# A two-layer attention, feed-forward and mixture-of-experts kernel: attention's preparation cut up and moved

**Trace summary.** How to read it: one execution, slowest core, us unless ns; L and a number is a source line. 1 busy time by engine, 2 the same in 40 slices (tenths; PEclk the granted TensorE clock), 3 DMA queues, 4 the chain that set the end, 5 groups by cost and what they waited for, 6 DMA issues and landing times.

```text
span 1233.0 us, 28513 instructions
## 1 busy us (share of the span) xinstructions
PE 1028.2 (83%) x9367; PEld 743.8 (60%) x9428; DVE 889.2 (72%) x2037; ACT 579.4 (47%) x1083; POOL 669.4 (54%) x584
## 2 busy tenths in 40 slices
PE   6678888768878876788888664699999999999996
PEld 2345555544444442455555453588888888888885
DVE  4877888776999878688886787366666666666663
ACT  1456665547888963666655440222333223322331
POOL 4257777766667553577776600245454454445453
PEclk6789999989999996999999865699999999999998
DMA  9011111204111100111112185222222323223220
GB/s 310 3 35 36 35 36 35 74 18 139 46 59 52 35 35 1 35 53 53 53 64 76 52 260 171 70 40 44 43 45 43 50 43 51 40 47 49 45 41 17
DMA packets 55965, 74.99 MB, mean 61 GB/s; under 512 B 11154, under 2 KB 44308, under 8 KB 55764
## 3 DMA queue, kind: packets, MB, share of 16 engines
q1 hardware_dynamic: 38420, 46.13, 11.8%
q0 software_dynamic: 15168, 19.50, 9.7%
q10 hardware_dynamic: 2304, 8.39, 2.1%
HBM read 48.69 MB, written 27.13 MB: 61 GB/s over the span
## 4 chain that ended last, share of the span: by engine, by line
PE 51%; DVE 25%; POOL 9%; issue 5%; ACT 5%; DMA 3%; SPq 0%; POOLq 0%; another core or an unknown queue 0%; ACTq 0%; DVEq 0%
PE ps L780 17%; PE ps L794 16%; DVE WE L1113 5%; POOL area L1643 2%; POOL WE L1612 2%; PE ps L494 2%; DVE area L1188 2%; DVE WE L1096 2%; PE ps L562 2%; PE ps L768 1%; DVE WE L1350 1%; PE ps L545 1%; PE ps L547 1%; PE ps L546 1%; DVE WE L1128 1%
## 5 line engine op out<-in xcount | busy, mean ns | idle before, releaser
L1003 ACT ACTIVATE X<-ps,b1t 128x256 f32<-128x256 f32 x312 | 131.0, 471 | 334.5 <-PE ps L780 334.5
L1753 POOL DMA_INDIRECT out<-area x78 | 129.4, 1659 | 206.6 <-DMA out<-area 118.7
L780 PE MATMUL ps<-area,WE 128*128 128x256 f16 x1872 | 217.1, 276 | 5.2 <-DVE area L1495 3.4
L794 PE MATMUL ps<-WE,X 128*128 x1872 | 210.6, 273 | 0.0
L780 PEld LDWEIGHTS ps<-area,WE 128*128 x1872 | 183.8, 99 | 35.3 <-issue 10.5
L794 PEld LDWEIGHTS ps<-WE,X 128*128 128x128 f16 x1872 | 181.6, 98 | 20.3
L1643 POOL TENSOR_TENSOR area<-WE,area 128x512 f16<-128x512 f32 (+1 forms) x112 | 135.4, 1210 | 85.6 <-ACT WE L860 83.8
L857 ACT ACTIVATE area<-ps 128x512 f16<-128x512 f32 (+1 forms) x160 | 96.1, 601 | 104.0 <-remote 67.9
L1745 POOL DMA_INDIRECT area<-rows,area x82 | 83.7, 1021 | 94.5 <-DVE area L1531 59.4
L1113 DVE TENSOR_REDUCE WE<-ps 128x8 bf16<-128x616 f32 x128 | 101.3, 797 | 37.4 <-PE ps L494 36.8
L562 PE MATMUL ps<-WE,area 128*128 128x51 f16 (+1 forms) x1920 | 76.9, 187 | 43.9 <-DVE area L1188 19.2
(11 more groups left out here) (226 smaller groups left out, 1955.0 us busy)
## 6 DMA issues: line engine op xcount, KB each, us to landing
area<-ew SPq DMA_DIRECT2D x24, 512.0 KB, 3.9
WE<-late ACTq DMA_DIRECT2D x16, 512.0 KB, 6.4
WE<-ew SPq DMA_DIRECT2D x8, 512.0 KB, 5.3
late<-WE SPq DMA_DIRECT2D x8, 512.0 KB, 3.0
late<-area SPq DMA_DIRECT2D x8, 512.0 KB, 2.8
out<-X SPq DMA_DIRECT2D x8, 512.0 KB, 4.7
rows<-area SPq DMA_DIRECT2D x8, 512.0 KB, 4.5
X<-x SPq DMA_DIRECT2D x3, 1024.0 KB, 12.1
```

Source lines behind the costliest of these rows:

```text
L780: last = T.matmul(ps[:, H1 + q, (m % 2) * ST:(m % 2 + 1) * ST], lw, xsT[:, par, w, c, :], start=n == 0, stop=n == 5)
L794: last = T.matmul(ps[:, YB2[s_], 0:D], hid[:, par, w, m * ST + s_ * P:m * ST + (s_ + 1) * P], rw, start=n == 0, stop=n == 3 * MC - 1)
L1003: last = A.activation(gel[:, q, v * ST:(v + 1) * ST], ps[:, 1 + q, v * ST:(v + 1) * ST], ACT.Gelu, bias=b1t[:, bass.ds(e * MC + 2 * q + v, ...
L1753: G.indirect_dma_start(out, bass.IndirectOffsetOnAxis(ap=scatter_now[:, par, s_:s_ + 1], axis=0), yb[:, par, s_, :], None, bounds_check=B ...
```

**Starting point.**

- median of 3 runs: 1230.99 us (1230.06 to 1234.47)
- profiled execution: its time; the span of its trace: 1234.9 us; 1233.0 us
- granted TensorE clock, mean: 0.923 of full speed
- PE, PEld busy: 1028.2 us (83%), 743.8 us (60%)
- DVE, ACT, POOL busy: 889.2 us (72%), 579.4 us (47%), 669.4 us (54%)

**Task.**

```
x = x + tanh(g_xattn[0]) * attention(layernorm(x), ctx, Wq, Wk, Wv, Wo, bo)       # x: 4 x 1024 x 256, ctx: 4 x 77 x 256, 16 heads
x = x + tanh(g_ffn[0])   * bitlinear(gelu(bitlinear(layernorm(x), w1, b1)), w2, b2)
x = x + tanh(g_xattn[1]) * attention(layernorm(x), ctx, Wq, bq, Wk, bk, Wv, bv, Wo, bo)
x = x + tanh(g_ffn[1])   * experts(x)      # logits = x @ Wr.T; softmax, top 2 of 8, renormalized

def bitlinear(x, w, b):                    # xn = rmsnorm(x); rows in 127 steps, weights in -1, 0, 1
    return activation_quant(rmsnorm(x)) @ weight_quant(w).T + b
def experts(x):
    for e in range(8):
        out += (gelu(x @ W1[e].T + b1[e]) @ W2[e].T + b2[e]) * w_e
```

**Patch.** In both layers only batch 0's keys and values are finished ahead of the first group. The masked keys of batches 1 to 3 are made on ScalarE (high halves) and GpSimd (low halves) in groups 0 to 4, their masked values in groups 0, 3 and 5. Layer 1's keys, the values of batches 0 to 2, its weights' split, and the first group's norm and queries move ahead of, and between, the last steps of the feed-forward layer. The first context loads are reordered: two tables that are needed late come after the attention weights. In the feed-forward layer a lag grows from 1 to 2, one small operation per tile moves from VectorE to GpSimd, and the first tile's preparation starts before the attention's last projection. In the router ScalarE makes the high halves instead of VectorE, with two buffers for the normalized rows; `ladder` gets a place of its own and is loaded early, and the weights are fetched back from SyncE's queue instead of ScalarE's.

```diff
+LAGS = {"small": 1, "multiple": 2, "transpose": 3, "evacuate": 3, "project": 4, "add": 4}
 
...
+        SELECT_AT, SELB = (0, 0, 3, 5), (2, 6)
...
@@ -394,10 +419,16 @@
                 sp.dma_start(rout[:, g * GT:(g + 1) * GT, 0:2 * D], xr[:, g % 2].bitcast(U16)).then_inc(sem(("rows_even", "rows_odd")[g % 2]), 16)
                 if g == 1:
                     store_x(NG - 1)
+                    sp.dma_start(ladder, count.bitcast(F16).rearrange("p (n i) -> p n i", i=PC)).then_inc(sem("ladder_in"), 16)
+                    sp.wait_ge(sem("late_out_even"), 16 * 2 * LATE)
+                    sp.wait_ge(sem("late_out_odd"), 16 * 2 * LATE)
+                if g >= 1:
+                    fetch(g - 1)
+            for n in range(NG - 1, 4 * LATE):
+                fetch(n)
             sp.wait_ge(sem("gates_ready"), 1)
             sp.dma_start(rout[:, :, 2 * D:], gates.rearrange("p t e -> p (t e)").bitcast(U16).rearrange("p (t e) -> p t e", t=NT)).then_inc(sem("gates_out"), 16)
             sp.wait_ge(sem("x_out"), 16 * NG)
-            sp.dma_start(ladder, count.bitcast(F16).rearrange("p (n i) -> p n i", i=PC)).then_inc(sem("ladder_in"), 16)
             sp.wait_ge(sem("onehot_used"), NPC + 2)
...
-                pe.wait_ge(sem("c_in"), 96)
-                pe.wait_ge(sem("vlo_ready"), B * (l + 1))
                 xh, xl, q0, q1, mxs, mt = query_jobs(l, 0, 0, 0, first=True)
-                xh()
-                xl()
-                pe.wait_ge(sem("wsplit"), 2 * (l + 1))
-                q0()
-                q1()
-                select_values(l)
+                if l == 0:
+                    keys(0)
+                    context_values(0, 0)
+                    context_values(0, 1)
+                    pe.wait_ge(sem("c_in"), 64)
+                    xh()
+                    xl()
+                    pe.wait_ge(sem("wsplit"), 1)
+                    q0()
+                    q1()
+                    context_values(0, 2)
+                context_values(l, 3)
+                select_values(l, 0)
                 pe.wait_ge(sem("kb0_ready"), l + 1)
                 for job in (*mxs, mt):
                     job()
-                pe.wait_ge(sem("kb_ready"), 3 * (l + 1))
-                pe.wait_ge(sem("v_ready"), KC * B * (l + 1))
+                pe.wait_ge(sem("vlo_ready"), B * (l + 1))
+                pe.wait_ge(sem("wsplit"), 2 * (l + 1))
+                pe.wait_ge(sem("ind_in"), 32)
                 scores(l, 0, 0, 0, 0)
                 scores(l, 0, 0, 0, 1)
                 for b in range(B):
                     batch(l, b, first=b == 0, last=b == B - 1)
-                for job in out_jobs(l, NG - 1):
-                    job()
...
+                c_hi, c_lo, p0, p1 = out_jobs(l, NG - 1)
+                c_hi()
+                if l == 0:
+                    xq_t(0, 0)
+                    pe.wait_ge(sem("wq_ready"), 2)
+                    pe.wait_ge(sem("fb_in"), 32)
+                    first_bias(0, 0)
+                c_lo()
+                p0()
+                p1()
             TQ, YB = 6, (7, 0)
...
                     batch(b, first=b == 0, last=b == B - 1)
-                for n in range(LAGS["project"]):
-                    behind(NT + n, TB + n)
+                xh, xl, q0, q1, *_ = query_jobs(1, 0, 0, 0)
+                pe.wait_ge(sem("gl_ready"), NT - 1)
+                keys(1)
+                behind(NT, TB)
+                context_values(1, 0)
+                pe.wait_ge(sem("gl_ready"), NT)
+                xh()
+                xl()
+                behind(NT + 1, TB + 1)
+                context_values(1, 1)
+                pe.wait_ge(sem("wsplit"), 3)
+                q0()
+                q1()
+                behind(NT + 2, TB + 2)
+                context_values(1, 2)
+                behind(NT + 3, TB + 3)
+                assert LAGS["project"] == 4
...
+            def more_keys(l, i, n):
+
+                if i == 0 and n == 0:
+                    act.wait_ge(sem("kb0_ready"), l + 1)
+                if i > 2 or n >= HG:
+                    return
+                b0, b1 = (1, 2) if i == 0 else (2, B)
+                for g in range(KC) if i == 0 else (i - 1,):
+                    last = A.mul(KB[:, b0:b1, 0, g, n * NK:(n + 1) * NK],
+                                 KTs[l][:, 0, g, b0 * NK:b1 * NK].rearrange("p (b k) -> p b k", k=NK), maskk[:, n:n + 1])
+                if n == HG - 1 and i != 1:
+                    last.then_inc(sem("kbhi_ready"), b1 - b0)
...
+                    more_keys(l, i, n)
...
             def attention(l):
-                prep(l)
-                act.wait_ge(sem("bq_ready"), l + 1)
                 g0 = NG * l
-                x_hi(g0)
-                q_hi(g0, 0, 0)
-                q_hi(g0, 0, 1)
-                late_keys()
+                if l == 0:
+                    exp_table()
+                    keys_hi(0)
+                    values_hi(0, 0)
+                    values_hi(0, 1)
+                    act.wait_ge(sem("c_in"), 64)
+                    A.activation(gsc[:, 2:4], gsr[:, 2:4], ACT.Tanh).then_inc(sem("tanh"), 1)
+                    A.activation(gsc[:, 4:6], gsr[:, 0:2], ACT.Tanh).then_inc(sem("tanh"), 1)
+                    weights_hi(0)
+                    x_hi(0)
+                    act.wait_ge(sem("bq_ready"), 1)
+                    q_hi(0, 0, 0)
+                    q_hi(0, 0, 1)
+                    values_hi(0, 2)
+                values_hi(l, 3)
                 m_t(g0, 0)
                 for b in range(B):
                     batch(l, b, first=b == 0, last=b == B - 1)
+                for q in range(LP + 1):
+                    if q < LP:
+                        late_hi(NG * (l + 1) - 1, 0, q)
...
 
             def router():
 
-                act.wait_ge(sem("late_out_even"), 16 * 2 * LATE)
-                act.wait_ge(sem("late_out_odd"), 16 * 2 * LATE)
-
-                def fetch(n):
-                    cols = slice(n % 4 * 2 * M, (n % 4 + 1) * 2 * M)
-                    act.dma_start(WE[:, E - LATE + n // 4, cols], lated[n // 4, :, cols]).then_inc(sem("late_loaded"), 16)
-                for g in range(NG):
+                def row_hi(g):
+                    act.wait_ge(sem("rxn_ready"), g + 1)
+                    after(act, ("rows_even", "rows_odd")[g % 2], 16 * (g // 2))
+                    after(act, "rT_ps", 2 * (g - 1))
+                    A.copy(xr[:, g % 2, :, 0:D], rxns[g % 2]).then_inc(sem("rhi_ready"), 1)
+
+                def rows_t(g):
+                    if g == 1:
+                        act.wait_ge(sem("late_out_even"), 16 * 2 * LATE)
+                        act.wait_ge(sem("late_out_odd"), 16 * 2 * LATE)
                     for a in range(2):
                         act.wait_ge(sem("rT_ps"), 2 * g + a + 1)
                         A.copy(xrT[g % 2][:, a], ps[:, RT[g % 2] + a, :].bitcast(F16).rearrange("p (c n) -> p c n", c=KC)).then_inc(sem("rT_ready"), 1)
-                    if g == 1:
-                        act.wait_ge(sem("att_out"), 4 * NG)
-                    if g:
-                        fetch(g - 1)
-                for n in range(NG - 1, 4 * LATE):
-                    fetch(n)
+                for g in range(2, NG):
+                    row_hi(g)
+                    rows_t(g - 2)
+                rows_t(NG - 2)
+                rows_t(NG - 1)
                 act.wait_ge(sem("tops_ready"), 1)
                 A.activation(wts[:, 0, :], wts[:, 0, :], ACT.Exp).then_inc(sem("exp_ready"), 1)
                 A.activation(warm[:], mhalf[:, 0:1], ACT.Gelu)
...
                 dve.wait_ge(sem("rxn_ready"), g + 1)
-                after(dve, ("rows_even", "rows_odd")[par], 16 * (g // 2))
-                after(dve, "rT_ps", 2 * (g - 1))
-                V_.tensor_copy(xr[:, par, :, 0:D], rxn).then_inc(sem("rhi_ready"), 1)
                 dve.wait_ge(sem("rhi_ready"), g + 1)
                 V_.tensor_tensor(xr[:, par, :, D:], rxn, xr[:, par, :, 0:D], ALU.subtract).then_inc(sem("rlo_ready"), 1)
...
             def attention(l):
-                V_.memset(one1, 1.0).then_inc(sem("one_set"), 1)
                 if l == 0:
+                    query_bias(0)
                     dve.wait_ge(sem("x_in"), 16)
-                norm_stats(NG * l, 0)
-                norm(NG * l, 0)
-                prep(l)
+                    norm_stats(0, 0)
+                    keys_lo(0)
+                    norm(0, 0)
+                    values_lo(0, 0)
+                    values_lo(0, 1)
+                    dve.wait_ge(sem("c_in"), 64)
+                    first_keys(0)
+                    weights_lo(0, 0)
+                    x_lo(0)
+                    weights_lo(0, 1)
+                    q_lo(0, 0, 0)
+                    q_lo(0, 0, 1)
+                    values_lo(0, 2)
+                else:
+                    dve.wait_ge(sem("ffn_out"), NT)
+                    first_keys(1)
+                values_lo(l, 3)
```

(126 more changed lines are left out.)

347 lines of the change are left out of this document (189 added, 158 removed).

**Effect.** New time over old: 1.0236, so slower.

The changed kernel takes 1261.06 us (median; 1260.35 to 1263.6) against 1232.51 us of the kernel before, measured again beside it: a ratio of 1.0236 (95% interval 1.0212 to 1.0259). It is slower by 28.5 us.

A forecast was written before the change was run, and what follows sets the result against it. Ahead of either attention and in the dispatch, a serial chain of short work and waits was taken to bound the kernel, not a full engine. 20 + 9 + 10 + 6 + 2 - 6 = 41 us; 1231 - 41 = 1190 us, between 1172 and 1212.

The forecast's parts named there:

- the price of the deferred work: In the attention's groups: deferred keys on ScalarE, the rest on VectorE and GpSimd, charged 3 us per layer, 6 us in all.
- strongest counter-case: Interleaved jobs hold in-order queues of drain and groups, 3.5 us in each of eight groups: 1232 or 1242 us; slower 0.03.
- Layer 0's start: Ahead of layer 0's attention: half the masked keys, three quarters of masked values, two value products leave the chain, some 9 us.
- layer 1's start: Ahead of layer 1's attention: keys, weights and queries go into the feed-forward drain; 14 us in place of 34.5, gaining 20 us.
- The early load of the dispatch's table: In the dispatch: 6.64 us load and 4.06 us idle time both go, 10 us, unless row lists then meet the fetched weights.
- The stretch of the last group and the feed-forward layer: Feed-forward steps 2 us; its earlier start, together with the router's high halves on ScalarE, 6 us.

**Why the prediction was wrong.**

It foretold 1190 us, 41 us faster, and the kernel became 28.5 us slower. The main cause is the masked values of batches 1 to 3, moved from the preparation into the attention's groups 0, 3 and 5. With these alone made at the first group's start, and all else of the change kept, the kernel took 1230.4 us, the same as before (a ratio of 0.9982, 0.9962 to 1.0001); that is 30.7 us back, more than the whole loss.

1. The step that failed is the price of the deferred work: 6 us, 3 per layer, for masked keys on ScalarE and the rest on VectorE and GpSimd. No row that it names gives this figure. The first seven groups of the two layers grew by 65.2 us (+36.8 and +28.4), 38.3 of them in groups 3 and 5 of the two layers, which rose from 26.4 to between 34.3 and 37.8 us, and 15.5 in the two groups 0. The four products and four casts of one batch had taken 1.6 us from the first of one batch to the first of the next in the preparation. That VectorE was busy for 21.7 of such a group's 26.4 us did not make the rest free: the queries' low halves, the eight maxima and the norm follow each other on it, and what stands ahead of them shifts them all.

2. Three things add up in such a group, as the trace of layer 1's group 5 shows. VectorE waits 2.39 us for TensorE's selection, where the wait at this point was 1.03 us. The eight instructions take 4.05 us instead of 1.6, since two casts run into GpSimd's work (1.11 and 1.75 us in place of 0.17 and 0.21). And the softmax's low halves, shifted, meet GpSimd too: 2.32 and 1.64 us in place of 0.68. Together 8.0 us, the growth of the group. Behind the late queries TensorE stood for 4.24 us, with scores of the present group issued behind the product that waited. Two runs price parts of this, and their gains overlap, since both shorten that stop: with the masked values one slot later, behind the queries' low halves, the kernel took 1250.1 us (11.0 us less); with the casts written ahead and the products left in the groups, 1244.0 us (17.1 us less).

3. The prediction's strongest counter-case, interleaved jobs that hold the in-order queues of the groups (1232 us, or 1242 us if the fetches delayed the gates too), had part of the mechanism: the place in VectorE's order cost 11.0 us. It did not name GpSimd holding VectorE. Its 3.5 us in each of eight groups was too small for the groups it hit, 6.9 to 11.4 us in six of them, and nearly nothing came in groups 1 and 2, which got only keys (+0.1 to +1.8 us). A slower kernel got 3 chances in 100, and an equal one 3, far too few, given that the trace before shows VectorE 82% busy in the groups 3 and 5 that got the work.

4. The gains were there, and in part only lent. Layer 0's start fell by 12.8 us (9 foretold) and layer 1's by 13.7 us (20 foretold). But group 0, to which some of that work went, grew by 6.9 and 8.7 us, so that start and group 0 together won some 6 and 5 us. With both the masked keys and the masked values put back to the front, the kernel took 1226.7 us, only 0.5% faster than before: layer 0's start and group 0 together were 6.4 us shorter than before, the drain, layer 1's start and its group 0 together 3.1 us. Against that, groups 1 to 6 of layer 0 stayed 9.2 us and those of layer 1 4.2 us longer than before in that run, though neither masked keys nor masked values were left in them. So part of the groups' 65.2 us seems to come from neither deferral, and its cause stays open.

5. The early load of the dispatch's table was to bring 10 us, the load and the idle time behind it. From the last logits to the first one-hot matmul it brought 4.0 (22.8 to 18.8 us): VectorE's own work on the ranks, which had run under the load, had ended at 753.83 us and the load at 753.70, so only the 4.06 us of idle time behind both could go. Last group, router and dispatch together fell by 9.0 us, the experts' stretch by 6.0 us, which was not foretold. The stretch of the last group and the feed-forward layer, foretold to gain, rose by 2.7 us; a scaling of weights on VectorE was held longer by GpSimd there, as told below. No run took these apart.

6. The deferred masked keys were the rival cause. With these alone at the front the kernel took 1254.9 us, 6.2 us less; the two groups 0 fell by 6.0 and 5.2 us and the starts grew by 0.9 and 1.0; with the masked values at the front already, putting them back brought 3.7 us. Why they cost 5 to 6 us in a group 0 that also holds masked values, and less else, stays open. So does the growth by 3.4 us of layer 0's groups 4 and 6, which got no masked values.

**What to carry to other kernels.**

Before work is moved out of a serial start into a pipeline of groups, look whether its engine has slack at that slot: at the order on the engine inside one group, and at what other engines issue behind the work that it delays, not only at the busy share. Count start and first group together before calling a shorter start a gain. The small copies on VectorE were cheap here only where GpSimd did not hold it (0.17 to 0.21 us, else up to 1.90): if such copies write constants, write them once, outside the loop.

**What the hardware showed that was not expected.**

A cast of 24 numbers per partition took between 0.20 and 1.90 us. Of the changed kernel's 32 small casts 14 took 0.17 to 0.21 us; the other 18, of 0.84 us and more, all end 0.03 to 0.08 us after the end of an instruction of GpSimd. In the changed kernel's timeline of GpSimd, these two stand beside the casts of 660.35 (1.11 us, to 661.46) and 661.83 (1.75 us, to 663.58):

```profile
660.26 1.16 POOL L1827 TENSOR_TENSOR area<-WE,area 128x512 f16<-128x512 f32 x1 [1.38 <-ACT WE L949]
661.38 2.12 POOL L1800 TENSOR_TENSOR area<-WE,area 128x1024 f16<-128x1024 f32 x1
```

They end at 661.42 and 663.50. The products with the mask, which read PSUM and one tensor of SBUF, kept their 0.55 us right beside. The softmax halves, with two inputs in SBUF, were held as well: that of 669.58 took 2.32 us where 0.68 is its length alone, and 28 of the 30 that took longer than 0.9 us end 0.54 to 0.56 us after the end of an instruction of GpSimd. The wait is inside the instruction's own duration and shows as busy time, not as idle time. The groups by line show how much it is, over the whole span; first before, then after (times executed, busy us, mean ns, idle us ahead and its releaser; the products, the casts, the softmax halves, and last a scaling of weights during the feed-forward layer):

```profile
L1078 DVE TENSOR_TENSOR WE<-ps,k 128x384 f16<-128x384 f32 (+1 forms) x32 | 12.5, 398 | 0.0
...
L1081 DVE CAST WE<-k 128x24 f16<-128x24 f32 (+1 forms) x32 | 5.9, 185 | 0.0
...
L1188 DVE TENSOR_TENSOR area<-WE,area 128x512 f16<-128x512 f32 (+1 forms) x48 | 55.8, 1162 | 6.0 <-ACT WE L860 5.9
...
L1373 DVE TENSOR_SCALAR area<-area 128x1024 f32<-128x1024 f32 x16 | 15.6, 977 | 0.6
```

```profile
L1211 DVE TENSOR_TENSOR WE<-ps,k 128x384 f16<-128x384 f32 (+1 forms) x32 | 12.8, 402 | 18.2 <-PE ps L475 18.2
...
L1214 DVE CAST WE<-k 128x24 f16<-128x24 f32 (+1 forms) x32 | 25.9, 809 | 0.0
...
L1320 DVE TENSOR_TENSOR area<-WE,area 128x512 f16<-128x512 f32 (+1 forms) x48 | 66.4, 1384 | 5.2 <-ACT WE L949 5.0
...
L1537 DVE TENSOR_SCALAR area<-area 128x1024 f32<-128x1024 f32 x16 | 30.7, 1918 | 0.6
```

The same instructions in the same number: the casts hold VectorE for 20.0 us more, the softmax halves for 10.6 us more, the scaling of weights for 15.1 us more, and the products for 0.3. That is more than the 31.6 us by which VectorE's busy time grew, since other work left VectorE. No line of the waits names GpSimd for the casts, the softmax halves or the scaling. Of the 16 scalings ten took 2.5 to 2.9 us after the change and two before, the rest some 0.7; each of the ten ends 0.55 or 0.56 us after the end of an instruction of GpSimd. They add up to as much (30.6 or 30.7 us) in all five runs of the experiments, so they do not explain the differences between those; what they cost the kernel was not tested.

The Trainium skill, "SBUF — State Buffer", section "Who interferes with whom", says that VectorE and GpSimd share a pair of ports under an exclusive lock held for a whole instruction, which VectorE needs in a two-port mode or with two inputs from SBUF. The trace agrees: the long casts end within 0.1 us of GpSimd's instruction, the softmax halves with two inputs in SBUF are held, and the products that read PSUM are not.
